# Softmax attention of a four-layer block: the first group prepared and stacked in two halves, its keys' split ahead of the normalisation, statistics taken in slot 2, and copies moved

**Profiler page.** One profiled execution on the slowest core, in us unless ns is written; L12 is line 12 of the kernel. 1 busy time (PEld: TensorE's weight loads), 2 busy tenths in 40 slices (PEclk: granted clock), 3 DMA queues, 4 the chain that ended last, 5 costly groups with the idle time before them and its releaser, 6 DMA issues.

```text
span 582.0 us, 16549 instructions
## 1 busy us (share of the span) xinstructions
PE 491.7 (84%) x5882; PEld 282.3 (49%) x5882; DVE 462.5 (79%) x1284; ACT 397.3 (68%) x949; POOL 349.7 (60%) x508
## 2 busy tenths in 40 slices
PE   3667888889886798998988997888888877999996
PEld 1344555556554453443433443555555553455553
DVE  4578778987876859889899786889999987776663
ACT  3335787878879558897977886777777744565561
POOL 5854566665756718788888687776878853001000
PEclk9967999999977889999999997989999979999999
DMA  7366313331201000000000003333333300001001
GB/s 202 94 150 171 69 47 80 93 94 34 51 1 41 1 1 1 1 1 1 2 0 2 0 2 91 92 93 92 90 90 90 72 2 1 19 18 36 18 18 37
DMA packets 30301, 29.07 MB, mean 50 GB/s; under 512 B 4312, under 2 KB 26768, under 8 KB 30240
## 3 DMA queue, kind: packets, MB, share of 16 engines
q1 hardware_dynamic: 28272, 25.84, 17.6%
q0 software_dynamic: 1104, 2.23, 1.6%
q10 hardware_dynamic: 864, 0.20, 0.2%
HBM read 9.11 MB, written 2.10 MB: 19 GB/s over the span
## 4 chain that ended last, share of the span: by engine, by line
PE 50%; DVE 19%; ACT 11%; issue 7%; SPq 7%; DMA 5%; POOL 2%; ACTq 0%; DVEq 0%; POOLq 0%
SPq L280 6%; DVE X L1171 5%; PE PO L1506 4%; DMA Qst<-QS 4%; PE PB L1835 3%; PE M L1354 2%; PE PA L1836 2%; PE PB L1836 2%; PE PA L1835 2%; PE PO L1768 2%; PE M L1578 2%; PE M L1713 2%; ACT Eq L566 2%; ACT xn L376 2%; DVE rowmax L1021 2%
## 5 line engine op out<-in xcount | busy, mean ns | idle before, releaser
L819 POOL TENSOR_SCALAR_AFFINE_SELECT Eq<-Eq 128x512 f32<-128x512 f32 x128 | 81.3, 660 | 61.8 <-ACT Eq L497 61.8
L497 ACT ACTIVATE Eq<-PB 128x512 f32<-128x512 f32 x128 | 69.6, 601 | 23.4 <-PE PB L1473 23.4
L744 POOL TENSOR_TENSOR rstd<-veps,halfneg 128x4 f32<-128x4 f32 x33 | 33.6, 1018 | 74.8 <-DVE veps L924 72.9
L1021 DVE TENSOR_REDUCE rowmax<-PA 128x4 f32<-128x512 f32 x86 | 57.1, 685 | 23.2 <-PE PA L1464 13.6
L566 ACT ACTIVATE Eq<-PO,G 128x128 f32<-128x128 f32 x256 | 69.8, 403 | 6.8 <-PE PO L1641 5.4
L856 POOL TENSOR_TENSOR Eq<-Eq 128x512 f32<-128x512 f32 x48 | 59.9, 1272 | 10.7 <-ACT Eq L566 10.2
L376 ACT ACTIVATE xn<-X,shift,rstd 128x128 f32<-128x128 f32 (+1 forms) x132 | 54.4, 491 | 10.2 <-POOL shift L746 9.7
L1506 PE MATMUL PO<-Eq,Vpad 128*32 128x128 f32 x1024 | 47.2, 297 | 13.3 <-ACT Oraw L482 10.3
L1171 DVE SCALAR_TENSOR_TENSOR X<-PA,G,X 128x128 f32<-128x128 f32 x160 | 43.1, 341 | 2.6 <-PE PA L1641 2.4
L1171 DVE SCALAR_TENSOR_TENSOR X<-PB,G,X 128x128 f32<-128x128 f32 x160 | 42.9, 339 | 0.8 <-PE PB L1641 0.5
L1506 PEld LDWEIGHTS PO<-Eq,Vpad 128*32 128x32 f32 x1024 | 24.9, 114 | 25.9 <-POOL Eq L819 6.4
(11 more groups left out here) (335 smaller groups left out, 1486.3 us busy)
## 6 DMA issues: line engine op xcount, KB each, us to landing
Kst<-KS SPq DMA_DIRECT2D x64, 128.0 KB, 2.8
Qst<-QS SPq DMA_DIRECT2D x64, 128.0 KB, 2.7
ctxg<-in_ctxT SPq DMA_DIRECT2D x17, 256.0 KB, 2.9
out_x<-X SPq DMA_DIRECT2D x8, 256.0 KB, 2.3
We<-in_We POOLq DMA_DIRECT2D x1, 1280.0 KB, 8.4
X<-in_x SPq DMA_DIRECT2D x2, 256.0 KB, 4.2
Qst<-mT SPq DMA_DIRECT2D x32, 8.0 KB
k<-in_k POOLq DMA_DIRECT2D x1, 256.0 KB, 4.4
```

Of the source, the lines that this page charges most:

```text
L497: nc.scalar.activation(Eq[c % NE][:, :, :].rearrange("s q t -> s (q t)"), PB[c % 2][:, :], ACT.Exp)\
L819: g_.affine_select(out=Eq[c % NE][:, :, :], in_=Eq[c % NE][:, :, :], compare_op=ALU.is_ge, fill=0.0, base=0, pattern=[[0, QUADS], [1, T]], ...
L1021: v.reduce_max(rowmax[:, b, i, :], PA[c % 3][:, :].rearrange("t (q s) -> t q s", q=QUADS), AX.X)\
```

**Old kernel.**

| | us |
|---|---|
| median of 3 runs | 588.81 |
| lowest, highest run | 586.0, 592.18 |
| the profiled execution, its own time | 583.87 |
| its span | 582.0 |

**Task.**

```python
x = x + tanh(g_xattn[0]) * softmax_attention(layernorm(x), ctx)   # 16 heads of 8, causal; keys and values from ctx
x = x + tanh(g_ffn[0])   * mixture(layernorm(x))                  # 20 experts, top 2 by softmax, exact gelu gate
x = x + tanh(g_xattn[1]) * linear_attention(layernorm(x), ctx)    # elu + 1 features, causal sums
x = x + tanh(g_ffn[1])   * mlp(layernorm(x))                      # 128-512-512-128, weights +1 or -1, relu
```

**Modification.** The first group is handled in halves of 256 columns. ACT splits the keys (`keys_high(0)`) ahead of the normalisation; normalisation, transposes, copies, projection and split of the queries then run by halves, in banks of their own (M0, M1 and PO0, PB1), and SP sends 16 transfers of half width in the order keys, queries, keys, queries where it sent 8. The first four slots wait for the first half only. DVE takes the second group's statistics behind the keys' low part.

In the slots, `ln_stats` moves from the end of slot 4 to the start of slot 2, and `raw_out` from the start of slots 1 and 5 to the end of slots 0 and 4 (in 4 ahead of Vpad). `weights_scaled` moves from the slots of n = 8 to slot 0 of groups 3 to 7, `weights_high` from slots 65 to 69 to slots 62 to 66, `weights_low` from slots 66 to 70 to slots 64 to 68. From slot 65 on the odd pairs' scores for exponentials go to PA0 and PA1, which the maxima have left, so scores may be one pair ahead. The ring of exponentials has 6 tiles where it had 4.

At the joint to the MLP, DVE takes the statistics of group 0 in step 3 and not 1, POOL's power follows in 4, ACT's normalisation in 5; `x_lo(0)` comes ahead of the last inversion; ACT takes the first relu ahead of `ln_norm(1)`.

```diff
 EXTRA = 1
-NE = 4
+NE = 6
...
             return [one, one, two, both, ONE[:, 0:width, :]]
...
+        LAST_MAXIMA = 8 * GROUPS - 8 - LEAD
...
+        def key_banks(pair):
...
+            return (PA0, PA1) if pair > LAST_MAXIMA and pair % 2 else (PB0, PB1)
...
-            for n in range(-1, GROUPS + 1):
+            def stack_half(dst, src, h, q, done):
+                cols_h = slice(h * (W // 2), (h + 1) * (W // 2))
+                sp.dma_start(dst[0][:, q, cols_h], src[32 * q:32 * q + 32, :, cols_h]).then_inc(done, 16)
...
+            def stack_first():
...
+                sp.wait_ge(S["kq_const"], 1)
+                sp.wait_ge(S["k_hi"], 1)
+                sp.wait_ge(S["k_lo"], 1)
+                for q in range(QUADS):
+                    stack_half(Kst, KS[0], 0, q, S["half_stacked"])
+                sp.wait_ge(S["half_q_hi"], 1)
+                sp.wait_ge(S["half_q_lo"], 1)
+                for q in range(QUADS):
+                    stack_half(Qst, QS[0], 0, q, S["half_stacked"])
+                for q in range(QUADS):
+                    stack_half(Kst, KS[0], 1, q, STACKED[0][q])
+                sp.wait_ge(S["q_hi"], 1)
+                sp.wait_ge(S["q_lo"], 1)
+                for q in range(QUADS):
+                    stack_half(Qst, QS[0], 1, q, STACKED[0][q])
...
+            stack_first()
+            for n in range(GROUPS + 1):
...
                 if n + 1 < GROUPS:
-                    if n < 0:
-                        sp.wait_ge(S["kq_const"], 1)
...
                         sp.wait_ge(S["pb_ps"], 16 * (n - 1))
-                    if n < 0:
-                        stack_keys(0)
...
                         stack(Qst, QS[0], (n + 1) % BUFS, q)
-                    if n >= 0:
-                        stack_keys(n + 1)
-                if n >= 0 and n + 2 < GROUPS:
+                    stack_keys(n + 1)
+                if n + 2 < GROUPS:
...
                 act.wait_ge(S["q_ps"], n + 1)
-                if known(n, 1):
-                    act.wait_ge(S["prep_q"], 1)
-                else:
-                    parts_read((n - 1) % BUFS, uses(n - 1) * PER_QUAD)
+                if known(n, 2):
+                    act.wait_ge(S["half_stacked"], 128)
+                parts_read((n - 1) % BUFS, uses(n - 1) * PER_QUAD)
...
                         act.wait_ge(S["pv_done"], done + 1 - NE)
-                    nc.scalar.activation(Eq[c % NE][:, :, :].rearrange("s q t -> s (q t)"), PB[c % 2][:, :], ACT.Exp)\
+                    nc.scalar.activation(Eq[c % NE][:, :, :].rearrange("s q t -> s (q t)"), key_banks(8 * n + pair)[c % 2][:, :], ACT.Exp)\
...
             nc.scalar.activation(cols[:, 5:6], cols[:, 0:1], ACT.Copy, scale=scale_q).then_inc(S["prep_q"], 1)
-            ln_norm(0, 0, None, None)
+            first_halves = ((slice(0, W // 2), "half_normed", "half_turned", "half_xnT", "half_q_ps", "half_q_hi", M0, M1),
+                            (slice(W // 2, W), "normed", "xnT_ps", "xnT_ready", "q_ps", "q_hi", PO0, PB1))
             keys_high(0)
-            normalised_t(0, 1)
-            queries_high(0)
+            act.wait_ge(S["ln_rstd"], 1)
+            for h, (_, normed, *_) in enumerate(first_halves):
+                for b in range(2 * h, 2 * h + 2):
+                    last = nc.scalar.activation(xn[:, b, :], X[:, b, :], ACT.Identity, bias=shift[:, b:b + 1],
+                                                scale=rstd[:, b:b + 1])
+                last.then_inc(S[normed], 1)
+            for cols_h, _, turned, ready, _, _, ps, _ in first_halves:
+                act.wait_ge(S[turned], 1)
+                nc.scalar.copy(xnT[:, cols_h], ps[:, cols_h]).then_inc(S[ready], 1)
+            act.wait_ge(S["prep_q"], 1)
+            for cols_h, _, _, _, projected, high, _, ps in first_halves:
+                act.wait_ge(S[projected], 1)
+                nc.scalar.activation(QS[0][:, 0:3:2, cols_h], ps[:, cols_h].unsqueeze(1).broadcast_to([128, 2, W // 2]),
+                                     ACT.Identity, bias=cols[:, 5:6]).then_inc(S[high], 1)
...
                     maxima_t(n - 1)
-                if p in (1, 5) and 2 <= n:
-                    raw_out(n - 2, p // 5)
...
                     exponentials(*divmod(s - 8 - LEAD, 8))
+                if p in (0, 4) and 2 <= n:
+                    raw_out(n - 2, p // 4)
...
                     normalised_out(n - 2)
-                if n == GROUPS and p < EQUADS:
-                    weights_scaled(p)
-                if n == GROUPS and 1 <= p <= EQUADS:
-                    weights_high(p - 1)
+                if p == 0 and 3 <= n < 3 + EQUADS:
+                    weights_scaled(n - 3)
+                if 8 * GROUPS - 2 <= s < 8 * GROUPS - 2 + EQUADS:
+                    weights_high(s - (8 * GROUPS - 2))
...
                     if n is None:
-                        if p == 4:
+                        if p == 5:
...
             x_hi(0)
+            relu_hi(u0h, "l1_ps", "u0_hi", 0)
             ln_norm(1, LN4 + 1, "t4_ps", 1)
-            relu_hi(u0h, "l1_ps", "u0_hi", 0)
...
                         power(n + (LN3 + 1))
-                    if p == 3 and n is None:
+                    if p == 4 and n is None:
...
             ln_stats(0, 0)
-            dve.wait_ge(S["x_second"], 16)
-            ln_stats(1, 1)
...
             keys_low(0)
-            queries_low(0)
+            dve.wait_ge(S["x_second"], 16)
+            ln_stats(1, 1)
+            for cols_h, high, low, ps in ((slice(0, W // 2), "half_q_hi", "half_q_lo", M1), (slice(W // 2, W), "q_hi", "q_lo", PB1)):
+                dve.wait_ge(S[high], 1)
+                v.scalar_tensor_tensor(QS[0][:, 1, cols_h], ps[:, cols_h], cols[:, 5:6], QS[0][:, 0, cols_h], ALU.add, ALU.subtract)\
+                 .then_inc(S[low], 1)
...
                     dve.wait_ge(S["x_rest"], 16)
+                if p == 2 and n < GROUPS:
+                    ln_stats((n + 2) % GROUPS, n + 2)
...
                     keys_low(n + 1)
-                if p == 4 and n < GROUPS:
-                    ln_stats((n + 2) % GROUPS, n + 2)
...
                     ln_stats(2, LN2 + 2)
-                if n == GROUPS and 2 <= p <= EQUADS + 1:
-                    weights_low(p - 2)
+                if n == GROUPS and p < EQUADS:
+                    weights_low(p)
...
-                        if p == 1:
+                        if p == 3:
...
                             ln_stats(1, LN4 + 1)
+                        if p == 7:
+                            x_lo(0)
...
             attention_schedule(dve, linear_group, step, 5)
-            x_lo(0)
...
                 rows = slice(ROWS * i, ROWS * i + ROWS)
-                last = mm(PB[j][:, q * T:(q + 1) * T], Kst[u][rows, q, cols_of(b)], Qst[u][rows, q, cols_of(b)],
+                last = mm(key_banks(8 * n + pair)[j][:, q * T:(q + 1) * T], Kst[u][rows, q, cols_of(b)], Qst[u][rows, q, cols_of(b)],
...
-                if maxima and maxima[1] == 0:
+                if maxima == (0, 0):
+                    pe.wait_ge(S["half_stacked"], 128)
+                if maxima and maxima in ((0, 4), *((g, 0) for g in range(1, GROUPS))):
...
                         pe.wait_ge(S[f"m_in{keys[0] % BUFS}"], uses(keys[0]) * 64)
-                    done = keys[0] * 16 + 2 * keys[1]
-                    if done >= 2:
-                        pe.wait_ge(S["e_exp"], done)
+                    at = keys[0] * 8 + keys[1]
+                    if at == LAST_MAXIMA + 1:
+                        pe.wait_ge(S["pa_free"], GROUPS * 16)
+                    if at > LAST_MAXIMA + 1:
+                        pe.wait_ge(S["e_exp"], 2 * at - 2)
+                    elif at >= 1:
+                        pe.wait_ge(S["e_exp"], 2 * at)
...
                 pe.wait_ge(S["xnT_ready"], n + 1)
-                if known(n, 1):
-                    pe.wait_ge(S["prep_q"], 1)
-                elif known(n, 4):
-                    pe.wait_ge(S["v_ready"], n - 1)
+                if known(n, 4):
+                    if n > 1:
+                        pe.wait_ge(S["v_ready"], n - 1)
...
             keys(0)
-            pe.wait_ge(S["normed"], 1)
-            transposes(M0, xn, "xnT_ps")
-            queries(0)
+            for h, normed, turned, ps in ((0, "half_normed", "half_turned", M0), (1, "normed", "xnT_ps", PO0)):
+                pe.wait_ge(S[normed], 1)
+                for b in range(2 * h, 2 * h + 2):
+                    last = nc.tensor.transpose(ps[:, cols_of(b)], xn[:, b, :], idf[:, :])
+                last.then_inc(S[turned], 1)
+            pe.wait_ge(S["prep_q"], 1)
+            for cols_h, ready, projected, ps in ((slice(0, W // 2), "half_xnT", "half_q_ps", M1), (slice(W // 2, W), "xnT_ready", "q_ps", PB1)):
+                pe.wait_ge(S[ready], 1)
+                mm(ps[:, cols_h], Wq0[:, :], xnT[:, cols_h], start=True, stop=True).then_inc(S[projected], 1)
...
             pe.wait_ge(S["pa_free"], GROUPS * 16)
+            pe.wait_ge(S["e_exp"], GROUPS * 16)
...
```

(1 more changed line is left out.)

2 lines of the change are left out of this document (1 added, 1 removed).

**Outcome.** The kernel now needs 3.1% less time.

The changed kernel took **569.3 us** (median of 4 runs, 567.23 to 571.53), the kernel before 587.4 in the same turn (4 runs); the ratio is 0.969, 95% interval 0.9645 to 0.9734. Timed a second time, beside other kernels, it took 571.64 against 587.34, ratio 0.9734 (0.9695 to 0.9773). Predicted were 571.0 and a range of 563 to 581. The profiled execution took 568.39, where the sum had put 566.1; its span is 566.6, 15.4 less than before. So the total holds, and the terms have to be looked at one by one.

A forecast was written before the change was run, and what follows sets the result against it. No engine is full; PE's work plus short waits bounds the even stretch, chains and ACT's or DVE's lists the rest. Gains 6.5 + 4.0 + 4.0 + 3.3 = 17.8 take 588.8 to 571.0 us, range 563 to 581.

The forecast's parts named there:

- First scores at 18.3, 2.7 earlier: First group: with halves and the keys split first, PE starts scoring at about 18.3 instead of 20.99.
- Both are covered to within 0.6: First group: slot 4's scores and ACT's queries split of group 1, queued behind the doubled transfers, are delayed at most 0.6.
- The statistics, and the maxima's transfers 5.0 earlier: Slots 0 to 11: earlier statistics give 1.4, We's load comes near 35, the first maxima land and slot 12 comes 5.0 earlier.
- The stage's sum: Everything up to slot 12 and its statistics: 5.0 plus 1.5, so 6.5 us gained, with ends of 2.0 and 8.5.
- Even groups, 0.8 a period: Even groups: earlier Oraw copies cut PE's waits, net 0.8 a period, 4.0 over five periods; ends 0 and 5.0.
- Last slots, 4.0: End of the softmax attention: ACT's list shortens and `weights_low` moves ahead of `prepare_rest`, 4.0 gained; ends 0 and 5.5.
- if POOL's masks and not DVE's list end the last slots: Last slots: a stated sign that the prediction is wrong; it had POOL end at 203.2, 1.6 ahead of the add.
- Joint, 3.3: Joint to the MLP: later statistics and earlier `x_lo(0)` bring the second matmuls to 485.2 instead of 488.61; ends 1.4 and 4.2.
- ACT did not become the bound: Rival (a), groups and last slots: ACT binds, groups give 0 and last slots 1, total 578.0; chance 0.14.
- the maxima's transfers moved: Rival (b), first stage, claimed they would not move, with We's load fully ahead: stage gives 2.0, total 576.5; chance 0.12.
- rival (e): Even groups: the clock falls, a period grows some 9, and from two of five periods on it decides; chance 0.04.
- rival (d): Stretches 36 to 44 and 184 to 190: PE's clock stays up as gaps shrink, upper ends, 565.6; chance 0.08.

The follow-up runs named there:

- the pieces: `prepare_rest` cut into 17 pieces over groups 3 to 7, against the changed kernel that runs it whole; 570.52 us, ratio 0.9703 to the kernel before.

**Why the prediction held, and where it did not.**

**First scores at 18.3, 2.7 earlier**: right, 18.26. "Both are covered to within 0.6" was wrong: the doubled transfers end ACT's split of group 1 (24.52, 25.25), worth 0.5 to 2.0 over all profiles, absorbed again two steps on. They landed at 24.41, not 23.4. The prediction took no shorter landing for a half; in the first group the queries' halves landed in 2.2 (median) where the whole ones took 2.6, and the keys' in 2.5 for 3.4. So the estimate of 0.15 was too small here.

**The statistics, and the maxima's transfers 5.0 earlier**: the load of We was issued at 35.31, as the step says (near 35). The maxima's transfers left at 36.71, 3.16 earlier and not 4.1. One missing point was the neighbour: I moved POOL's loads forward and asked only what they do to the maxima's transfers, not to the keys' of group 1. Their landing went from 2.9 to 4.2, though PE waited only 0.24 for it in this profile. The other was the clock: PE was granted 0.51 from 32 to 36, where it had 0.84 before (its score matmuls are slow from 32.1 on, before from 35.7), and I had moved everything ahead of slot 8 without asking at which pace PE would run there. What saved the term is that slot 12 no longer hung on the transfer but on PE's own work, 4.3 earlier (44.73 for 48.99), not 5.0. The stage's sum, 6.36 for 6.5, is one pair of profiles. Two profiles with the code before in this stretch put the first addition at 78.29 and 80.24; with the changed one it was at 71.40, 72.64, 73.05, 73.83, 73.86 and 74.90. The means are 6.0 apart, and the pair read here 6.9. So the term holds to about 1, with errors inside that nearly cancel; that is partly luck.

**Even groups, 0.8 a period**: 0.94. The copies give 0.61 by themselves; the statistics nothing by themselves and 0.33 on top. They were right as a pair: DVE's 1.5 gave nothing while PE still waited for Oraw (0.80 and 0.59 with the statistics alone), and 0.33 once it did not. `NE = 6` and the banks gave nothing, as predicted.

**Last slots, 4.0**: mis-sized, 3.05. The prediction named how it would fail, "if POOL's masks and not DVE's list end the last slots", and by 0.2 they do. Its margin was misread. It has POOL end 1.6 ahead of the addition, which is to the addition's end and leaves out that weighing and copying still follow the last mask. Before, the copy ended at 204.59 and the addition at 204.81, so the two were 0.2 apart even then:

```profile
204.00 0.59 ACT L482 COPY Oraw<-PO 128x512 f32<-128x512 f32 x1 [2.67 <-PE PO L1506]
...
204.13 0.68 DVE L1037 TENSOR_TENSOR X<-XB,M 128x512 f32<-128x512 f32 x1
```

The six masks beside `prepare_rest` took 0.87, the mean of all 128 is 0.657. A step that is moved earlier on DVE moves beside other masks, and the stall that went (ACT's list) was followed at once by the masks. In this pair the granted clock of these slots was nearly the same (0.77 and 0.80), so it does not explain the missing 0.95; but the same code moves here by 1.3 with it, and one pair of profiles is good to no more than that.

**Joint, 3.3**: 2.95, and 3.12 alone: 1.5 by the statistics, 1.5 by the low part of x.

**Not in the sum**: 1.24 lost between 204 and 450. No instruction there was moved, and it is within the scatter of this stretch. From the last addition of the softmax attention to the one ahead of the joint, six profiles of the kernel before, with one part of the change or none, took 259.1 to 260.2, and six of the changed kernel and its variants without the pieces took 259.1 to 261.5; this pair has 259.14 and 260.38. So it is not a cost of the change that these runs show. In this pair the shift goes from 13.73 to 13.26 at the next addition, 12.91 at 385.86 and 12.49 at 463.27. The profiles differ there in where the granted clock falls (0.55 at 355 to 360 before, 0.54 at 345 to 350 after, and 0.69 at 390 to 395 and at 375 to 380), which fits but was not tested.

**Against the rivals**: ACT did not become the bound (15.48 busy in 18.2), and the maxima's transfers moved. The clock stayed at 1.00 in the even groups, against rival (e). It did not stay up elsewhere, as rival (d) has it: 0.60 from 36 to 44, and 0.50 from 170 to 176 in the last slots. The forecast itself, the likeliest case, was what happened; the total came as near as it did with 2.4 too much in the profile's sum.

**What to carry to other kernels.**

When a change makes one engine's list earlier, list every transfer that this releases and look at all transfers in flight in that window, not only at the one you want to speed up: statistics that save 1.5 us on paper gave nothing alone, and with them the keys' landing, with 448 KB of weights sent into it, went from 2.9 to 6.8. Parts of a change that each gain little alone can be worth more together, so test the pair before you drop one. Where two engines' lists end within 0.2 us, a gain on one is worth just those 0.2; measure that margin to the instruction that both lead to, with all that still follows on each side. And compare two profiles only where PE ran at the same pace, by the granted clock and by the duration of a matmul, or take several of the same code.
